# Self- and cross-attention scores as products over 32 rows per head, with the gates' tanh and the masks later in their engines' orders

**Profile.** The page is one execution under the profiler, slowest core; times in us unless marked ns, Lnnn a source line. Parts: engine busy times, 40 slices in busy tenths (PEclk is TensorE's granted clock), DMA queues, the critical chain, the costliest instruction groups (busy, mean ns, idle before and its releaser), DMA issues.

```text
span 988.3 us, 16716 instructions
## 1 busy us (share of the span) xinstructions
PE 918.8 (93%) x6208; PEld 689.0 (70%) x6208; DVE 501.9 (51%) x1864; ACT 425.9 (43%) x1078; POOL 40.2 (4%) x65
## 2 busy tenths in 40 slices
PE   1999999979899999999989999988899999999997
PEld 0778777556557878778866787756565678886886
DVE  1576544554443324968228655436343443367741
ACT  0766623222224135858137573331333313376641
POOL 3000010000000000000000001000000000000000
PEclk9999999886669999999999999998776899999999
DMA  9200210400000002002230002131000000110000
GB/s 320 97 1 1 87 43 2 171 2 1 1 1 1 1 1 86 1 1 98 76 108 1 2 1 86 43 133 41 1 2 1 2 1 1 41 46 1 2 1 22
DMA packets 23248, 37.69 MB, mean 38 GB/s; under 512 B 2400, under 2 KB 17328, under 8 KB 23168
## 3 DMA queue, kind: packets, MB, share of 16 engines
q1 hardware_dynamic: 20656, 29.97, 8.9%
q0 software_dynamic: 912, 3.51, 1.0%
q10 hardware_dynamic: 1600, 3.15, 0.9%
HBM read 35.57 MB, written 1.05 MB: 37 GB/s over the span
## 4 chain that ended last, share of the span: by engine, by line
PE 80%; DVE 8%; issue 6%; DMA 3%; ACT 2%; SPq 1%; POOL 0%; POOLq 0%; DVEq 0%; ACTq 0%
PE bank L1011 30%; PE bank L1024 15%; PE bank L916 8%; PE bank L1000 6%; PE bank L988 5%; PE bank L961 5%; PE bank L940 4%; PE bank L1033 4%; DMA gates_raw<-gates 1%; DVE qc_tmp L1463 1%; PE bank L950 1%; DVE unread L1485 1%; DVE masked L1485 1%; DMA out<-x 1%; PE bank L1078 1%
## 5 line engine op out<-in xcount | busy, mean ns | idle before, releaser
L1294 ACT ACTIVATE probs<-masked,negmax 128x256 f32<-128x256 f32 x256 | 127.1, 499 | 44.9 <-DVE negmax L1485 31.3
L1485 DVE CUSTOM_DVE_ANT_0 masked<-bank,media 128x256 f32<-128x256 f32 x256 | 95.7, 421 | 49.0 <-PE bank L916 37.3
L1312 ACT ACTIVATE probsT<-bank 128x512 f32<-128x512 f32 (+1 forms) x128 | 60.1, 552 | 59.9 <-PE bank L950 31.2
L1503 DVE TENSOR_SCALAR probs<-probs,rsum 128x256 f32<-128x256 f32 x256 | 78.9, 351 | 4.6
L1011 PE MATMUL bank<-hT,w_gu 128*128 128x256 f32 x320 | 77.2, 399 | 1.4 <-DVE hT L1457 1.4
L1011 PEld LDWEIGHTS bank<-hT,w_gu 128*128 128x128 f32 x320 | 63.1, 200 | 13.4 <-DVE hT L1457 2.2
L961 PE MATMUL bank<-ident,probs 128*128 128x128 f32 x512 | 69.2, 276 | 3.5 <-DVE negmax L1485 2.7
L961 PEld LDWEIGHTS bank<-ident,probs 128*128 128x128 f32 x512 | 57.2, 140 | 20.6 <-issue 12.6
L916 PE MATMUL bank<-kT,qT 64*128 64x256 f32 x512 | 64.5, 390 | 0.0
L1011 PE MATMUL bank<-hT,w_q 128*128 128x256 f32 x256 | 59.8, 380 | 2.6 <-DVE negmax L1485 2.6
L988 PE MATMUL bank<-probsT,v 128*64 128x256 f32 x512 | 61.4, 384 | 0.8 <-ACT probsT L1203 0.5
(11 more groups left out here) (163 smaller groups left out, 1427.2 us busy)
## 6 DMA issues: line engine op xcount, KB each, us to landing
w<-L_W SPq DMA_DIRECT2D x8, 1024.0 KB, 7.6
w_kv<-L_Wkv SPq DMA_DIRECT2D x6, 512.0 KB, 4.6
w_q<-L_Wq SPq DMA_DIRECT2D x3, 1024.0 KB, 7.2
w_o<-L_Wo SPq DMA_DIRECT2D x3, 1024.0 KB, 5.6
w_gu<-L_v_gate SPq DMA_DIRECT2D x2, 688.0 KB, 4.2
w_gu<-L_l_gate SPq DMA_DIRECT2D x2, 688.0 KB, 5.9
w_gu<-L_v_up SPq DMA_DIRECT2D x2, 688.0 KB, 7.2
w_gu<-L_l_up SPq DMA_DIRECT2D x2, 688.0 KB, 8.4
```

Source lines behind the costliest of these rows:

```text
L1294: last = nc.scalar.activation(probs[:, m % PROBS, t, :], masked[:, m % MASKED, t, :], ACT.Exp, bias=negmax[:, m % SMALL, t:t + 1], scale=-1.0,
L1312: nc.scalar.activation(probsT[:, n % PTS, 0:cols], src[:, 0:cols], ACT.Exp, scale=sign).then_inc(free, 1)
L1485: last = nc.vector.tensor_tensor_reduce(out=less, in0=bank_of(step)[:, t * T:t * T + cols], in1=mask, scale=1.0, scalar=BIG, op0=ALU.add, ...
L1503: last = ts(p_t, p_t, rsum[:, m % SMALL, t:t + 1], None, ALU.mult)
```

**Starting point.**

| what | before |
|---|---|
| median of three (lowest to highest) | 989.4 us (986.18 to 994.47) |
| profiled execution, its span | 990.11 us, 988.3 us |
| busy: PE, PEld, DVE, ACT, POOL | 918.8, 689.0, 501.9, 425.9, 40.2 us |
| chain that ended last, by engine | PE 80%, DVE 8%, issue 6%, DMA 3%, ACT 2% |
| its largest wait for a transfer | gates_raw<-gates, 14.40 us from 7.51 |
| TensorE's mean granted clock | 0.937 |
| granted clock in windows of 10 us from 220 to 300 | 0.62 0.53 0.99 0.50 0.84 0.50 0.81 0.66 |
| the same from 700 to 780 | 0.68 0.80 0.88 0.50 0.84 0.50 0.74 0.66 |
| products of L916: over 64 and over 8 rows, 256 columns | median 376 and 374 ns |

**Task.**

```python
# L0 and L3 (DIM 256, 16 heads of 64)
qn = layernorm(x, ln_q_g, ln_q_b)
k, v = split(media @ Wkv)
attn = softmax(where(media_mask, (qn @ Wq * scale) @ k.T, min))
x = x + tanh(attn_gate) * (attn @ v @ Wo)
x = x + tanh(ff_gate) * (gelu(layernorm(x, ln_ff_g, ln_ff_b) @ W1) @ W2)
...
# L1 (H 256, 16 heads of 16; cross: 16 heads of 8)
q, k = apply_rotary(q, k, position_ids, l)
ctx = sdpa(q, k, v, causal=True)          # 16 elements per head
hidden_states = residual + where(vm, ctx @ v_dense, ctx @ l_dense)
cq = heads(rms_norm(hidden_states, ln_post_cross_w) @ cq_w, NH, CHD)
cctx = sdpa(cq, ck, cv, causal=False)     # 8 elements per head
hidden_states = hidden_states + cctx @ cdense_w
```

**Change tried.** The products of `scores` and `flipped` take 32 rows in both phases. GpSimd fills the key tile with -1 and the two query tiles with zeros ahead of the writes of rotary and qsplit, which wait for it; VectorE's own small fill of -1 goes. ScalarE takes the tanh ahead of the exponential of head 8 of the first sequence. The scheduler holds both masks until 14.5 and 20.5, and starts ScalarE at 6 instead of 12.

```diff
+    steps += [("zero", 0, b, 0), ("zeroq", 1, b, 0), ("zeroq", 2, b, 0)]
...
+    elif kind == "zeroq":
+        if p == 1:
+            n("ff2", 6, 3, 0)
+        else:
+            n("flipped", 1, H - 4, 0)
...
-FIRST = {"ctxT": 6.0, "stats": 8.0, "kproj": 8.5, "vproj": 11.0, "qproj": 14.0, "out": 22.0, "ff1": 40.0, "qk": 40.0, "ckv": 40.0,
+FIRST = {"masks": 14.5, "ctxT": 6.0, "stats": 8.0, "kproj": 8.5, "vproj": 11.0, "qproj": 14.0, "out": 22.0, "ff1": 40.0, "qk": 40.0, "ckv": 40.0,
...
-SECOND = {"ctxT": 15.0, "stats": 16.0}
+SECOND = {"masks": 20.5, "ctxT": 15.0, "stats": 16.0}
...
-    free = {"PE": 0.0, "DVE": 0.0, "ACT": 12.0, "POOL": 0.0}
+    free = {"PE": 0.0, "DVE": 0.0, "ACT": 6.0, "POOL": 0.0}
...
-                            q, k, j, r, rows = qs[s], ks[s], hd // 4, 32 * a, SD
+                            q, k, j, r, rows = qs[s], ks[s], hd // 4, 32 * a, 32
...
-                            q, k, j, r, rows = qc[s], kc[s], hd // 4, 32 * a, CD
+                            q, k, j, r, rows = qc[s], kc[s], hd // 4, 32 * a, 32
...
-                q, k, rows = (qs[s], ks[s], SD + 1) if phase == 1 else (qc[s], kc[s], CD + 1)
+                q, k, rows = (qs[s], ks[s], 32) if phase == 1 else (qc[s], kc[s], 32)
...
-            act.wait_ge(gates_loaded, 16)
-            nc.scalar.activation(gates[:, :], gates_raw[:, :], ACT.Tanh).then_inc(setup_act, 1)
...
+                    if step == ("probs", 0, 0, 8):
+                        act.wait_ge(gates_loaded, 16)
+                        nc.scalar.activation(gates[:, :], gates_raw[:, :], ACT.Tanh).then_inc(setup_act, 1)
...
+                    pool.wait_ge(vs_zeroed, nth["POOL", step])
+                    nc.gpsimd.memset(k_tok[s][:, :, :, :], -1.0).then_inc(behind_ready, 1)
+                    pool.wait_ge(behind_ready, behind_no["POOL", step])
+                elif kind == "zeroq":
+
+                    if phase == 1:
+                        wait_filled(pool, ("ff2", 6, b, 0))
+                        nc.gpsimd.memset(q_tok[s][:, :, :, :], 0.0).then_inc(behind_ready, 1)
+                    else:
+                        wait_filled(pool, ("flipped", 1, b, H - 1))
+                        nc.gpsimd.memset(qc_tmp[s][:, :, :, :, :], 0.0).then_inc(behind_ready, 1)
+                    pool.wait_ge(behind_ready, behind_no["POOL", step])
...
-                    nc.vector.memset(k_tok[s][:, i, :, SD:SD + 1], -1.0)
+                    dve.wait_ge(behind_ready, max(behind_no["POOL", (kind, phase, b, 0)] for kind, phase in (("zero", 0), ("zeroq", 1))))
...
+                    dve.wait_ge(behind_ready, behind_no["POOL", ("zeroq", 2, b, 0)])
```

More of the change, by code:

```diff
@@ L55 @@
     "kproj": [("PE", .9), ("ACT", .6)], "vproj": [("PE", .95), ("ACT", .6)], "qproj": [("PE", 1.76), ("ACT", .6)],
-    "ff1": [("PE", 1.76), ("ACT", .65, "gelu")], "qk": [("PE", 3.75)], "rotary": [("DVE", 2.4)], "zero": [("POOL", 2.2)], "halves": [("POOL", 1.0)],
+    "ff1": [("PE", 1.76), ("ACT", .65, "gelu")], "qk": [("PE", 3.75)], "rotary": [("DVE", 2.4)], "zero": [("POOL", 3.6)], "zeroq": [("POOL", 1.4)], "halves": [("POOL", 1.0)],
     "v": [("PE", 1.76), ("ACT", .7)], "stackT": [("PE", .48), ("ACT", .6)], "ckv": [("PE", .9)], "ksplit": [("DVE", 2.0)],
@@ L118, in vector_only @@
     steps += [(kind, phase, b, i) for phase in PHASES if PHASES[phase] == "x" for i in range(H) for kind in ("probs", "divide")]
-    steps.append(("zero", 0, b, 0))
+    steps += [("zero", 0, b, 0), ("zeroq", 1, b, 0), ("zeroq", 2, b, 0)]
     return steps + ([("pos", 1, 0, 0), ("halves", 1, 0, 0)] if b == 0 else [])
@@ L217, in needs @@
         n("values", 0, 3, 0)
+    elif kind == "zeroq":
[3 more added lines that the diff above has]
+            n("flipped", 1, H - 4, 0)
     elif kind == "rotary":
         n("qk", 1, i)
+        n("zero", 0, 0)
+        n("zeroq", 1, 0)
         if (b, i) == (0, 0):
@@ L237, in needs @@
         n("cq", 2, 0)
+        n("zeroq", 2, 0)
     elif kind == "gateup":
@@ L715, in fused_layers @@
         gap_zeroed = sem("gap_zeroed")
+        behind_ready = sem("behind_ready")
         acts_zeroed = sem("acts_zeroed")
@@ L779, in fused_layers @@
                            for e in ("DVE", "POOL"))
+        behind_no = {("POOL", st): n + 1 for n, st in enumerate(st for st in order["POOL"] if st[0] in ("zero", "zeroq"))}
         zero_no = {st[2]: n + 1 for n, st in enumerate(st for st in order["POOL"] if st[:2] == ("stats", 5))}
```

**Forecast.** The prediction took TensorE (93% busy) to bound the kernel. It took 12 us for the start and 33 us for the cross stage's clock off 989.4 us, giving 944 us, with a range of 926 to 970.

**Effect.** Run time went down by 3.6%.

| | before | after |
|---|---|---|
| median of four | 990.42 us | 955.45 us |
| lowest to highest | 986.18 to 994.47 us | 951.68 to 956.28 us |
| ratio to before | | 0.964 (95%: 0.9591 to 0.9689) |
| span of the profiled execution | 988.3 us | 953.9 us |
| TensorE's mean granted clock | 0.937 | 0.973 |

A forecast was written before the change was run, and what follows sets the result against it.

The forecast's parts named there:

- The main cause: Cross stage: products over 32 rows hold TensorE's high clock level at no cost per product, counted as 33 us.
- the link of rows and clock: Cross stage: clock 0.50 after products over 8 and 9 rows, 1.00 in a window with 16 and 17.
- two thirds, 33 us: Two cross stretches lack 25.5 and 24 us of full clock; two thirds counted, as faster products meet VectorE's maxima sooner.
- The step that failed: the start: Kernel start: context copy at about 8.3, first projections at about 9 for 22.46; up to 13.4 us, counted as 12.
- The new fills: The new zeroing on GpSimd, busy 40.2 us of 988, is not on the path.

**Why the prediction was right, and where it was wrong.**

**The main cause, as forecast: products over more rows keep TensorE's clock up in the cross-attention stage.** The forecast gave 33 us of a gain of 45 to this. Measured, the whole change took the kernel from 990.42 to 955.45 us. Beside the other runs the kernel before took 991.01 us. With only the rows put back to 16, 17, 8 and 9, and all fills and engine orders kept, it took 987.9 us; with only the rows and the fills, and the old start with its orders, 955.13 us. So the rows are worth 32.5 us with the new start in both kernels. With the old start in both the difference is 36 us, of which the traces put some 3 us ahead of the products whose rows changed, where transfers landed sooner (L0's scores began at 30.37 for 33.50). Either way the rows carry nearly all of the gain. The cross phase carries it: with 32 rows there alone the kernel took 957.56 us.

**It is the clock and not the product.** Before, TensorE was 10.00 of 10 us busy from 270 to 280, with products over 9 rows among its work, and was granted 0.50. With 32 rows the 738 or 739 products of the second round's cross stage ran at 0.91 for 0.72 and took 72 us for 86; with all else kept and only the rows put back they took 89, at 0.67. Sixteen products at the full level take 1.15 us with 9 rows and with 32, so rows that hold only zeros behind the queries add no time. The forecast read the link of rows and clock from two windows of the kernel before, one with 8 and 9 rows at 0.50 and one with 16 and 17 rows at 1.00. The second, from 160 to 170, cannot bear that alone: besides those products it holds sixteen of a feed-forward layer over all 128 rows, 3.62 us of it:

```profile
161.18 3.62 PE L1024 MATMUL bank<-w,g_act 128*128 128x256 f32 x16
```

The run with only the rows put back is what shows the link. The Trainium skill, "TensorE: Matmul & The Clock Gate", Part 1, says that "the default state is throttled, and activity releases the throttle." This trace agrees only in part: a TensorE that the profile shows busy for 10.00 of 10 us was at the lower level, so being busy did not release it, and the clock rose when only the rows of the products were changed (0.67 to 0.91 in that stage); the measurement decides. The Trainium skill, "TensorE: Matmul & The Clock Gate", Part 2, "LDWEIGHTS (loading the stationary operand)", says that a weight load's time goes by its columns and not by its rows; the traces agree, with means of 185 ns for 16 rows and 186 ns for 64, both of 128 columns.

**Why the size came out right.** The forecast counted two thirds, 33 us, of the clock that the two cross stretches lacked (49.5 us), since faster products would have to wait for the maxima that VectorE takes of their scores. That reason was only a small part: TensorE's waits for those maxima rose from 7.0 to 8.3 us in all. So it is in part luck that 33 us comes so near to the measured 32.5. The rest stayed lost because the clock still falls in one window of each round (0.58 from 250 to 260, 0.52 from 720 to 730), and because a part is given back between the rounds: with the orders of before, a wait of 2.6 us became 3.9 us, and the two windows around it lack 3.4 us of full clock. TensorE comes to that place 19.75 us earlier than before, and the transfer of x that is waited for is issued only 18.65 us earlier; that the wait is longer for this reason is read from the traces and was not tried.

**The step that failed: the start.** The forecast said that with the tanh and the masks moved back the first projections would go at about 9 us for 22.46, and counted 12 us. They did go at 8.34, but the gain ended at the next link. VectorE's normalised tile needs a root from GpSimd, and GpSimd first issues eleven transfers and makes three fills, until 19.1 us; the root came at 19.14, the tile at 19.97, after 8.30 us of waiting, and the clock of TensorE, which had idled, was down to 0.81 and 0.68 in the windows from 10 to 30. L0's scores began at 30.14 for 33.50. With the new start but without the rows the kernel took 987.9 us, a ratio of 0.996 to before; on top of the rows the new start gave nothing measurable. Before, GpSimd's issues had been hidden: they and its fills ended at 19.2, and it then waited 3.42 us for VectorE, which made the masks first, the second of them from 19.97 on, and came to the variance only from 21.29 on, so that the root came at 22.62 (timeline of before):

```profile
21.29 0.75 DVE L1385 BATCH_NORM_STATS2 stats<-x 128x6 f32<-128x256 f32 x2
...
22.62 0.71 POOL L1349 TENSOR_TENSOR rstd<-ms,half 128x2 f32<-128x2 f32 x1 [3.42 <-DVE ms L1395]
...
33.50 3.72 PE L916 MATMUL bank<-kT,qT 64*128 64x256 f32 x32
```

With the root ahead of the transfers and fills the kernel took 945.83 us, 9.6 us less, and L0's scores began at 21.70: most of the 12 us were there to be had, one link further on. That time is also near what the forecast, 944 us, had added up; the change as it stood lacked this link.

**The new fills.** GpSimd's busy time rose from 40.2 to 51.8 us without harm, as forecast: with the fills, the new start and the narrow rows the kernel took 987.9 us, not more than before.

**What to carry to other kernels.**

Where TensorE is busy all the time at half its clock, look at how many rows its products take: here, filling unused rows of narrow products, with zeros behind the queries, at no time per product, was worth 3.3%. A wait taken off the start is worth only the distance to the next wait: follow every input of the next step, also the engine that issues transfers ahead of its arithmetic. A clock that is down behind a wait is part of that wait's price.

**What the runs showed that was not expected.**

**32 rows do not prevent every fall of the clock; they also end a fall sooner.** In the kernel after, the products over 32 rows slow down behind two short waits for VectorE. TensorE's timeline:

```profile
249.24 1.12 PE L926 MATMUL bank<-kc,qc 32*128 32x256 f32 x10 [0.34 <-DVE qc_tmp L1486]
251.23 0.41 PE L1043 MATMUL bank<-ident,qc_tmp 128*128 128x128 f32 x2 [0.87 <-DVE qc_tmp L1486]
251.57 2.72 PE L926 MATMUL bank<-kc,qc 32*128 32x256 f32 x16
...
254.85 2.61 PE L950 MATMUL bank<-qc,kc 32*128 32x256 f32 x16
...
262.82 1.15 PE L950 MATMUL bank<-qc,kc 32*128 32x256 f32 x16
```

Sixteen products that take 1.15 us elsewhere take 2.72 and 2.61 here, after idle times of 0.34 and 0.87 us; the same happens from 718 on. With only the rows put back, in the same order, the same place looks so:

```profile
258.91 0.41 PE L1043 MATMUL bank<-ident,qc_tmp 128*128 128x128 f32 x2 [0.87 <-DVE qc_tmp L1486]
259.25 2.72 PE L926 MATMUL bank<-kc,qc 8*128 8x256 f32 x16
...
271.34 2.09 PE L950 MATMUL bank<-qc,kc 9*128 9x256 f32 x16
...
277.73 1.07 PE L1010 MATMUL bank<-probsT,vc 128*32 128x256 f32 x16
```

The fall is the same with 8 and 9 rows, down to the 2.72 us. But with 32 rows the products that begin 11.25 us behind the start of the slow ones take 1.15 us again, and with 9 rows those that begin 12.09 us behind it still take 2.09; full speed is back only at 277.73. Another fall is gone altogether: behind an idle time of 1.12 us the eight products with w_cq take 2.08 us from 244.25 with the narrow rows, and behind one of 1.13 us they take 1.10 from 240.47 with 32. So a short wait alone does not bring a fall about; what else led to the one that stayed is open.

Executions of one kernel also follow the clock: with the old start and 32 rows the fastest, 949.16 us, had a mean clock of 0.986 and the slowest, 956.93 us, 0.977.
